# A language-model layer on one core: values stored without ones, expert products and row units redistributed among the projection jobs

**Trace summary.** One profiled execution on the slowest core, in us unless ns is written; L12 is line 12 of the kernel. 1 busy time (PEld: TensorE's weight loads), 2 busy tenths in 40 slices (PEclk: granted clock), 3 DMA queues, 4 the chain that ended last, 5 costly groups with the idle time before them and its releaser, 6 DMA issues.

```text
span 856.8 us, 17002 instructions
## 1 busy us (share of the span) xinstructions
PE 814.8 (95%) x6018; PEld 416.7 (49%) x6018; DVE 730.6 (85%) x1392; ACT 549.2 (64%) x1120; POOL 256.8 (30%) x485
## 2 busy tenths in 40 slices
PE   2989988999999999999999999999999999999978
PEld 2766764444444444444444444444444444444446
DVE  3567649889999999999999999999999999898345
ACT  1224313677777778777777778777777777777631
POOL 7722002133334433343323333242323222222100
PEclk9999998899999999999999999999999999999989
DMA  9987998545774567655674467545674467430012
GB/s 237 266 262 222 252 212 183 68 68 85 100 111 78 85 95 109 87 89 82 100 107 81 83 93 113 84 85 88 101 97 74 75 104 109 72 56 9 7 37 86
DMA packets 53691, 93.21 MB, mean 109 GB/s; under 512 B 13652, under 2 KB 39528, under 8 KB 50280
## 3 DMA queue, kind: packets, MB, share of 16 engines
q1 hardware_dynamic: 47592, 73.26, 51.4%
q0 software_dynamic: 3552, 14.68, 6.1%
q10 hardware_dynamic: 2464, 4.19, 1.9%
HBM read 70.53 MB, written 18.87 MB: 104 GB/s over the span
## 4 chain that ended last, share of the span: by engine, by line
PE 82%; DMA 7%; DVE 4%; POOL 3%; ACT 2%; issue 1%; SPq 1%; DVEq 0%; ACTq 0%; POOLq 0%
PE ps L1004 24%; PE ps L989 23%; PE ps L973 22%; PE ps L976 5%; PE ps L1040 4%; DMA work<-in_L_ffn_w 3%; POOL h L527 2%; PE ps L961 2%; DMA qst<-mrow 2%; DMA vst<-v_ones 1%; PE ps L1088 1%; ACT work L683 1%; PE ps L1013 1%; DVE mx L790 1%; DMA v_ones<-vt 1%
## 5 line engine op out<-in xcount | busy, mean ns | idle before, releaser
L683 ACT ACTIVATE work<-ps 128x512 f32<-128x512 f32 (+1 forms) x960 | 477.5, 555 | 151.7 <-PE ps L989 134.0
L790 DVE TENSOR_REDUCE mx<-ps 128x1 f32<-128x512 f32 (+3 forms) x912 | 535.9, 650 | 25.3 <-PE ps L976 15.9
L973 PE MATMUL ps<-kst,qst 96*128 96x512 bf16 (+3 forms) x1152 | 324.0, 331 | 6.5 <-DVE mx L790 3.5
L989 PE MATMUL ps<-qst,kst 99*128 99x512 bf16 (+3 forms) x1152 | 306.6, 328 | 5.3 <-DMA qst<-mrow 3.6
L1004 PE MATMUL ps<-work,vst 128*32 128x512 f32 (+3 forms) x2304 | 220.8, 493 | 0.7 <-POOL work L584 0.7
L584 POOL TENSOR_SCALAR_AFFINE_SELECT work<-work 128x512 f32<-128x512 f32 x192 | 124.4, 648 | 235.7 <-ACT work L683 233.8
L973 PEld LDWEIGHTS ps<-kst,qst 96*128 96x128 bf16 x1152 | 113.1, 98 | 103.4 <-DVE mx L790 48.5
L989 PEld LDWEIGHTS ps<-qst,kst 99*128 99x128 bf16 x1152 | 99.8, 97 | 130.2 <-ACT work L683 51.7
L976 PE MATMUL ps<-mask_r,mask_l 128*128 128x128 bf16 x768 | 149.1, 222 | 0.0
L1004 PEld LDWEIGHTS ps<-work,vst 128*32 128x32 f32 x2304 | 57.6, 109 | 103.9 <-ACT work L683 49.2
L976 PEld LDWEIGHTS ps<-mask_r,mask_l 128*128 128x128 bf16 x768 | 76.2, 99 | 31.2 <-issue 1.1
(11 more groups left out here) (85 smaller groups left out, 421.1 us busy)
## 6 DMA issues: line engine op xcount, KB each, us to landing
qst<-q_parts SPq DMA_DIRECT2D x144, 128.0 KB, 6.3
kst<-k_parts SPq DMA_DIRECT2D x144, 128.0 KB, 7.0
vst<-v_ones SPq DMA_DIRECT2D x24, 512.0 KB, 10.9
work<-in_L_ffn_w POOLq DMA_DIRECT2D x24, 256.0 KB, 6.8
work<-in_L_ffn_w POOLq DMA_DIRECT2D x6, 1024.0 KB, 9.4
q_parts<-qT SPq DMA_DIRECT2D x64, 96.0 KB, 2.0
v_ones<-vt SPq DMA_DIRECT2D x16, 256.0 KB, 5.7
q_parts<-qst SPq DMA_DIRECT2D x16, 192.0 KB, 6.9
```

Source lines behind the costliest of these rows:

```text
L683: act.activation(dst, src, ACT.Exp).then_inc(key_used, 1)
L790: dve.tensor_reduce(mx[:, heads[0]:heads[-1] + 1, i, half], src, AX.X, ALU.max).then_inc(nat_used, 1)
L973: last = pe.matmul(o, qst[0:KS, s.u, q0:q0 + P], kst[0:KS, s.u, S * a + k0:S * a + k0 + w], start=True, stop=not diag)
L989: last = pe.matmul(ps[:, ST_BANK + unit % ST_RING, x_h * w:(x_h + 1) * w], kst[0:KM, s.u, S * a + P * j:S * a + P * (j + 1)], qst[0:KM, s. ...
```

**Starting point.**

| | before |
|---|---|
| median of 3 runs | 862.5 us (859.06 to 864.7) |
| profiled execution, its own time | 858.89 us |
| its span | 856.8 us |
| TensorE busy | 814.8 us (95%) |
| VectorE busy | 730.6 us (85%) |
| ScalarE busy | 549.2 us (64%) |
| GpSimd busy | 256.8 us (30%) |
| moved by DMA | 93.21 MB |

**Computes.**

```python
h = jnp.take(W, x, axis=0)                          # 2 x 1024 tokens, 256 wide
# attention on layernorm(h)
qkv = x @ Wqkv_w.T + Wqkv_b                         # 16 heads of 16
mask = jnp.triu(jnp.full((S, S), NEG), 1)
context = _self_attention(q, k, v, mask)
for _ in range(2):
    context = _self_attention(context, k, v, mask)
h = h + context.reshape(B, S, 256) @ out_w.T + out_b
# experts on layernorm(h), 8 experts of 256 x 1024 x 256, no activation between
mid = jnp.einsum('amh,ehn->aemn', x, w1)
h = h + jnp.einsum('aemn,enh->amh', mid, w2)
```

**Patch.** The values are written to DRAM without the columns of ones, four blocks in one transfer, and are read into a new buffer `vin`; GpSimd copies them into `vst`, whose ones are set once at the start. Behind jobs 5 to 22 stand nine parts of the expert products (18 before), behind the jobs 23 to 36 nineteen. The row units start behind job 27 instead of 29, so that 30 of the 38 lie among the jobs. The buffer `rs` has two places instead of three and lies in `cT`.

```diff
-NAT_FROM, NAT_PER = 24, 3
-def front_mul(k):
+EARLY_JOBS, EARLY_PARTS = 18, 9
+NAT_FROM, NAT_PER = 22, 3
+def parts_by(p):
+    if p < EARLY_JOBS:
+        return (p + 1) * EARLY_PARTS // EARLY_JOBS
+    late = 4 * (NEXP - 1) - EARLY_PARTS
+    return EARLY_PARTS + (p + 1 - EARLY_JOBS) * late // (32 - EARLY_JOBS)
+
+def front_muls(k):
     p = k - MUL_LEAD
-    return divmod(4 + p, 4) if 0 <= p < 4 * (NEXP - 1) else None
-def front_turn(k):
-    p = k - MUL_LEAD
-    return (2 + p // 4, p % 4) if 0 <= p < 4 * (NEXP - 2) else None
+    return [divmod(4 + x, 4) for x in range(parts_by(p - 1), parts_by(p))] if p >= 0 else []
+def front_turns(k):
+    return [(e + 1, part) for e, part in front_muls(k) if e + 1 < NEXP]
...
-LOADS = len(PIECES_Q) + len(PIECES_K) + 1
+LOADS = len(PIECES_Q) + len(PIECES_K)
...
-        v_d = nc.dram_tensor("v_ones", [BG, P, TB, 2 * GW], F32, kind="Internal").ap()
+        v_d = nc.dram_tensor("v_rows", [BG, P, TB, GW], F32, kind="Internal").ap()
...
-        vt = sb("vt", [P, 4, GROUPS, HG, 2, HD], F32)
+        vt = sb("vt", [P, 2, GROUPS, 4, GW], F32)
+        vin = sb("vin", [P, 3, TB, GW], F32)
...
-        rs = sb("rs", [P, 3, 512], F32)
+        rs = cT[:].rearrange("p r k c -> p r (k c)")
...
-                for k in range(4 * n, 4 * n + 4):
-                    sp.wait_ge(job_dve, k // 2 + 1)
-                    dst = v_d[GROUPS * b:GROUPS * (b + 1), :, k % TB, :].rearrange("g s f -> s g f")
-                    sp.dma_start(dst, vt[:, k % 4].rearrange("p g h o d -> p g (h o d)")).then_inc(vt_out[k % 4], 16)
+                sp.wait_ge(job_dve, 2 * n + 2)
+                at = GROUPS * b
+                dst = v_d[at:at + GROUPS, :, 4 * half:4 * half + 4, :].rearrange("g s j f -> s g (j f)")
+                sp.dma_start(dst, vt[:, n % 2].rearrange("p g j f -> p g (j f)")).then_inc(vt_out[n % 2], 16)
...
-                sp.dma_start(vst[:, s.u].rearrange("p j h d -> p (j h d)"),
-                             v_d[at].rearrange("s j f -> s (j f)")).then_inc(stack_in[s.u], 16)
+                if s.n > 2:
+                    sp.wait_ge(v_set, s.n - 2)
+                sp.dma_start(vin[:, s.u].rearrange("p j f -> p (j f)"),
+                             v_d[at].rearrange("s j f -> s (j f)")).then_inc(v_in[s.u], 16)
...
-            pool.memset(vt[:], 1.0).then_inc(consts, 1)
...
             load_w1(3)
+            pool.wait_ge(consts, 4)
+            pool.memset(vst[:], 1.0).then_inc(consts, 1)
...
+            def spread_values(s):
+                pool.wait_ge(v_in[s.u], 16 * (s.n // 3 + 1))
+                if s.n > 2:
+                    pool.wait_ge(prob_used, NQ * (s.n - 2))
+                pool.tensor_copy(vst[:, s.u, :, :, 0:HD], vin[:, s.u].rearrange("p j (h d) -> p j h d", d=HD)).then_inc(v_set, 1)
...
                 for what, *at in PLAN:
+                    if what == "copy" and at[0] == 0 and has_next:
+                        spread_values(s.add(1))
...
+            spread_values(Step(0, 0))
             split_max(Step(0, 0), 0)
...
+                if qd == 0:
+                    pe.wait_ge(v_set, s.n + 1)
                 pe.wait_ge(key_used, exp_unit(s.n, qd) + 1)
...
-                if front_mul(k):
-                    mul_w(*front_mul(k))
+                for e, part in front_muls(k):
+                    mul_w(e, part)
```

More of the change, by code:

```diff
@@ L319, in layer @@
         part_out = [sem(f"part_out{r}") for r in range(4)]
-        vt_out = [sem(f"vt_out{r}") for r in range(4)]
+        vt_out = [sem(f"vt_out{r}") for r in range(2)]
+        v_in = [sem(f"v_in{u}") for u in range(3)]
+        v_set = sem("v_set")
         w_first = [sem(f"w_first{e}") for e in range(2)]
@@ L351, in layer @@
                 jobs += [("turn", 2 * n + 2, 0), ("turn", 2 * n + 3, 0)]
-            jobs += [("v", 2 * n, 0), ("v", 2 * n + 1, 0)]
+            jobs += [("v", 2 * n, n), ("v", 2 * n + 1, n)]
         RING = 2
@@ L424, in parts_landed @@
                     sp.wait_ge(part_out[r], 16 * 4 * (b + 1))
-                    sp.wait_ge(vt_out[r], 16 * 2 * (b + 1))
+                for r in range(2):
+                    sp.wait_ge(vt_out[r], 16 * (b + 1))
             def load(s):
@@ L619, in make_mid @@
                 act.wait_ge(x_rest, x_n + 1)
-                act.copy(parts[x_n % 4][:, 1, :], rs[:, x_n % 3, :]).then_inc(x_mid, 1)
+                act.copy(parts[x_n % 4][:, 1, :], rs[:, x_n % 2, :]).then_inc(x_mid, 1)
             act.wait_ge(bias_ready, 1)
@@ L759, in make_rest @@
                 dve.wait_ge(x_hi, x_n + 1)
-                if x_n >= 3:
-                    dve.wait_ge(x_lo, x_n - 2)
-                dve.tensor_tensor(rs[:, x_n % 3, :], xs[:, x_n % 3, :], parts[x_n % 4][:, 0, :],
+                if x_n >= 2:
+                    dve.wait_ge(x_lo, x_n - 1)
+                dve.tensor_tensor(rs[:, x_n % 2, :], xs[:, x_n % 3, :], parts[x_n % 4][:, 0, :],
                                   ALU.subtract).then_inc(x_rest, 1)
@@ L766, in make_low @@
                 dve.wait_ge(x_mid, x_n + 1)
-                dve.tensor_tensor(parts[x_n % 4][:, 2, :], rs[:, x_n % 3, :], parts[x_n % 4][:, 1, :],
+                dve.tensor_tensor(parts[x_n % 4][:, 2, :], rs[:, x_n % 2, :], parts[x_n % 4][:, 1, :],
                                   ALU.subtract).then_inc(x_lo, 1)
@@ L830, in _ @@
                         blk = 2 * a + r
[L831 to L834, removed]
+                        if blk % 4 == 0 and c >= 2:
+                            dve.wait_ge(vt_out[c % 2], 16 * (c // 2))
                         last = dve.tensor_tensor(
-                            vt[:, blk % 4, :, :, 0, :],
-                            ps[:, k % RING, 256 * r:256 * r + 256].rearrange("p (g h d) -> p g h d", g=GROUPS, h=HG),
-                            bias_v[:].rearrange("p (g h d) -> p g h d", g=GROUPS, h=HG), ALU.add)
+                            vt[:, c % 2, :, blk % 4, :],
+                            ps[:, k % RING, 256 * r:256 * r + 256].rearrange("p (g f) -> p g f", g=GROUPS),
+                            bias_v[:].rearrange("p (g f) -> p g f", g=GROUPS), ALU.add)
                     last.then_inc(job_dve, 1)
-                if front_turn(k):
-                    turn_w(*front_turn(k))
+                for e, part in front_turns(k):
+                    turn_w(e, part)
                 first_rows(front_nat(k))
@@ L1062, in step @@
                         turn_max(s, 1)
-            pe.wait_ge(consts, 5)
+            pe.wait_ge(consts, 4)
             for k, (kind, a, c) in enumerate(jobs):
```

**Estimate beforehand.** The prediction took TensorE to bound the kernel from 220 us on, with the gain in the front: 3.0 + 4.5 = 7.5 us, so 862.5 - 7.5 = 855 us, between 846 and 864.

**After the run.** The edit cost 0.72% of the run time.

The changed kernel takes 867.69 us (median of 8 runs, 865.08 to 868.22), the kernel before beside it 861.05 us (8 runs, 859.06 to 864.7). The ratio is 1.0072, with a 95% interval of 1.0054 to 1.0091: slower by 0.7%, some 6.6 us. The forecast had been 855 us.

A forecast was written before the change was run, and what follows sets the result against it.

The forecast's parts named there:

- The steps cost the same: From 220 us on, one GpSimd copy a step is added, taken to be hidden at 1.16 us: 0 us change.
- Batch 0 is finished up to 15 us earlier: In the front: nine expert products, 1.73 us each, move from the first 18 jobs behind them, finishing batch 0 earlier.
- The stack lands before the row units ask for it, 3.0 us gain: Front, until 114.95 us: the load of values, halved and no longer awaited, lands before row units ask: 3.0 us gone.
- Idle time and clock at the end of the front, 4.5 us back: From 140 to 160 us: of 7.4 us in TensorE idle time and low clock, some 60%, 4.5 us, comes back.
- The strongest way to the other side: Five experts' weights stream in 14 jobs beside first stacks' loads; 4 us waits for three experts would give 867 us.

**Why the prediction was wrong.**

The changed kernel is slower, by 0.7%, because its new placement of products and row units makes TensorE wait for transfers in the front: TensorE stands idle 19.85 us between 20 and 160 us instead of 11.94 us. With the new placement alone the kernel took 871.49 us (ratio 1.0091), with the new storage of the values alone 862.46 us (0.9988). The transfers are late because they crowd. The weights of two experts fit in the buffers, so each load of weights waits until earlier products or transposes are done. With half as many products among jobs 5 to 22, the loads are requested later (the last at 124.78 us instead of 97.64 us); the DMA engines are less used early (141 instead of 231 GB/s from 40 to 60 us; with the storage of values alone it was 176, so that part of this is not the placement's), and the weights then run beside the store and the loads of the first stack. With the later weights cut to one eighth of their bytes and nothing else changed, the changed kernel took 853.05 us and the kernel before 853.54 us (ratios 0.9899 and 0.9903 to the kernel before with full loads, each within some 0.4% either way): the loss was gone. These two kernels leave out the rest of the weights and don't compute the layer.

On transfers issued from different engines, the Trainium skill, "DMA: Bandwidth & Descriptors", section "Issuing engines are not separate DMA queues", says that they run on the same 16 DMA engines and interleave. The traces agree: a store issued by SyncE took 3.4 us to release its successor with the GpSimd queue's weights cut, and 10.2 us with them whole.

Point by point:

- **The steps cost the same: right.** It is 661.2 us before and 661.6 us after from the first to the last product with the values. The GpSimd copy takes 0.61 us, less than the 1.16 us taken for it, and hides.
- **Batch 0 is finished up to 15 us earlier: right in kind.** Its last store of values started 13.9 us earlier.
- **The stack lands before the row units ask for it, 3.0 us gain: the step that failed.** It is 9.06 us of wait instead of 2.99 us, a loss of 6.1 us. The prediction moved the stack but not the asker. TensorE works in program order, and taking products and two jobs from ahead of the row units brought it to them 17.3 us earlier, with the stack only 11.3 us earlier, because the store took 10.10 instead of 6.82 us. That is the crowding and not the new layout: the same store took 6.22 us with the storage of values alone, and 3.4 us until its successor was issued with the lighter weights, where the row units didn't wait for the stack at all. With the products one behind each job and the row units early, the wait was 7.2 us and the kernel took 870.93 us. With the products thinned and the row units late, the wait for the stack was gone, one of 13.5 us for weights stood in its place, and the kernel took 867.54 us. So each move costs when added alone to the new storage.
- **Nothing was put down for the early jobs: missed.** The products among them filled the time in which TensorE waits for its banks. Without them a wait of 0.4 us of a projection job became 6.8 us, and the two jobs behind it ran mostly at the lower level of the clock, 1.2 GHz (6.19 instead of 3.44 us; the granted clock from 40 to 60 us is 0.83), together some 9 us. Neither is all of this the products', nor is it all lost. With the same early work and only the row units later, the wait was 3.5 us and the kernel still took 867.54 us; with the storage of values alone, all products in place, it was 2.7 us without a loss; and products taken out there are done later.
- **Idle time and clock at the end of the front, 4.5 us back: the waits fell, the gain did not come.** With eight row units instead of 14 at the end, their waits for VectorE fell from 3.5 to 1.0 us. The low clock didn't vanish: it moved from the stretch at 140 us (0.74 before, 0.94 after) to the ones at 40 and 100 us (0.83 and 0.76), each behind an idle stretch, and to 0.81 from 160 to 180 us. Reckoned as in the forecast, the lost share of the clock times the busy time of each stretch, the lower clock cost an estimated 7.9 us from 20 to 160 us, and 7.5 us before. There was no net gain; with the lighter weights too the change gained no more than 0.5 us (853.05 against 853.54 us).
- **The strongest way to the other side** was named as weights that stream beside the first stacks, with three waits of 4 us for weights and 867 us. The crowding came, and so did the time, but not by that path: TensorE waits for weights 0.6 us in the changed kernel, and for the stack 9.1 us. That 867 us was so near is in part luck. With the row units put back behind job 29 the wait for weights appeared, as one of 13.5 us, at 867.54 us.
- **The storage of values** brought 0.9988 alone: the 3.0 us ascribed to the lighter, no longer awaited load of values were not gained. With it alone the row units still waited 2.3 us, for the load of keys.

How far the row units' move would cost without any crowding of transfers was not measured by itself.

**What to carry to other kernels.**

When work moves in an engine's program order, compute both sides of each wait it passes: when the data arrives, and when the engine now asks. Work that fills a latency is worth its place even when it is needed only much later, and where its input comes through a small ring of buffers, holding it back also holds back the loads, which then meet other transfers. Cutting the bytes of one stream in both versions, with every instruction kept, tells crowding from order in one pair of runs.

**What the runs showed of the hardware.**

A tiny VectorE operation stood still beside a GpSimd memset. The sum of the variance and a constant (128x4) takes 0.17 us; in the changed kernel it took 3.01 us. GpSimd set two 3x4096 tiles there, one after the other, and the operation ended 0.03 us behind the second. Timelines of the changed kernel, of the one with the products back, and of the one with the row units back behind job 29 (start, duration):

```profile
35.24 7.07 POOL L558 MEMSET kst<- 3x4096 bf16 x2
39.33 3.01 DVE L758 TENSOR_SCALAR var<-mv 128x4 f32<-128x4 f32 x1
```

```profile
35.05 7.07 POOL L555 MEMSET kst<- 3x4096 bf16 x2
39.66 2.49 DVE L755 TENSOR_SCALAR var<-mv 128x4 f32<-128x4 f32 x1
```

```profile
35.62 7.08 POOL L558 MEMSET kst<- 3x4096 bf16 x2
39.08 0.17 DVE L758 TENSOR_SCALAR var<-mv 128x4 f32<-128x4 f32 x1
39.59 0.18 DVE L762 RECIPROCAL rstd<-std 128x4 f32<-128x4 f32 x1 [0.34 <-ACT std L652]
39.81 4.01 DVE L764 TENSOR_SCALAR hn<-h,mv,rstd 128x256 f32<-128x256 f32 x4
```

In the first two the memsets end at 42.31 and 42.12 us, and the operation at 42.34 and 42.15 us. In the kernel with the values' storage alone it was 2.57 us long and ended at 42.76 us, the memsets at 42.73 us. In the third timeline the operation starts at 39.08 us, just before the first memset ends, and takes its 0.17 us; there the block falls on the next operation of the same kind, four of 128x256 that took 4.01 us instead of 1.38 us, while a reciprocal of 128x4 in between kept its 0.18 us. In the kernel before the memsets began 2.4 us earlier and ended at 39.95 us, with the operation at 39.83 us and 0.17 us long; the new setting of `vst`, 2.68 us on GpSimd, stands ahead of them in the changed kernel and pushes them onto it. The Trainium skill, "SBUF — State Buffer", section "SBUF: two separate sides", says that GpSimd and a VectorE operation in a 2-port perf mode take a shared pair of ports as an exclusive lock, held for a whole instruction, and that the other blocks fully. These ends agree; that the stalled operations ran in such a mode no row here shows. The transposes and the batch statistics that ran beside the same memsets kept their durations: four of the statistics took 1.37 us in both kernels. The kernels with the products thinned show the price: the projection job behind it waited 6.8 us with the operation blocked, 3.9 us with the values stored as before, where the operation took 0.71 us, and 3.5 us where it got in before the second memset. That this is worth little in the end is shown by the storage of values alone, which has the block and isn't slower (0.9988).
